# A recurrent kernel: VectorE's filler work in halves, the odd update split, silu and row statistics on ScalarE

**Trace summary.** How to read it: one execution, slowest core, us unless ns; L and a number is a source line. 1 busy time by engine, 2 the same in 40 slices (tenths; PEclk the granted TensorE clock), 3 DMA queues, 4 the chain that set the end, 5 groups by cost and what they waited for, 6 DMA issues and landing times.

```text
span 2643.6 us, 39815 instructions
## 1 busy us (share of the span) xinstructions
PE 2503.3 (95%) x10001; PEld 1302.1 (49%) x10001; DVE 2155.6 (82%) x9727; ACT 825.8 (31%) x1354; POOL 1275.2 (48%) x2485
## 2 busy tenths in 40 slices
PE   6899999999999999999999999999999999999986
PEld 3445554555554555544554554455545555555443
DVE  4688888888888888888888888888888888888875
ACT  3333223333223333223333233333223333223310
POOL 2355554455554455554455554455554455554442
PEclk8999999999999999999999999999999999999997
DMA  3111121122121122111122111122111122111112
GB/s 106 24 40 46 34 55 46 46 56 50 36 50 48 45 56 52 36 48 48 45 56 56 36 43 48 48 53 56 38 42 48 49 53 56 40 39 51 29 36 50
DMA packets 99778, 125.03 MB, mean 47 GB/s; under 512 B 32159, under 2 KB 48735, under 8 KB 99552
## 3 DMA queue, kind: packets, MB, share of 16 engines
q1 hardware_dynamic: 98912, 121.43, 18.6%
q10 hardware_dynamic: 640, 1.05, 0.2%
HBM read 71.96 MB, written 33.55 MB: 40 GB/s over the span
## 4 chain that ended last, share of the span: by engine, by line
DVE 53%; POOL 33%; issue 10%; PE 3%; DMA 0%; ACT 0%; POOLq 0%; SPq 0%; DVEq 0%
POOL dw L347 27%; DVE wq L710 14%; DVE dw L733 12%; DVE dw L720 7%; POOL ln L363 5%; DVE wT L737 4%; DVE bank L651 3%; DVE xnorm L657 3%; DVE sgT L696 3%; DVE xg L666 3%; DVE G L679 2%; DVE o L704 1%; PE bank L940 1%; DVE ys L687 1%; PE bank L880 0%
## 5 line engine op out<-in xcount | busy, mean ns | idle before, releaser
L347 POOL TENSOR_TENSOR dw<-q,minus_half 8x1 f32<-8x1 f32 x2048 | 1101.7, 538 | 1269.8 <-DVE wq L710 1255.9
L973 PEld LDWEIGHTS bank<-Mscan,wT 128*65 128x65 f32 x2046 | 217.3, 136 | 767.4 <-issue 761.3
L733 DVE SCALAR_TENSOR_TENSOR dw<-dw 8x128 f32<-8x128 f32 x1024 | 347.8, 340 | 219.7 <-POOL dw L347 203.5
L940 PE MATMUL bank<-xnorm,gateT 128*128 128x512 f32 x1024 | 506.1, 598 | 0.9 <-issue 0.9
L931 PE MATMUL bank<-xnorm,gateT 128*128 128x512 f32 x1024 | 504.6, 595 | 0.0
L973 PE MATMUL bank<-Mscan,wT 128*65 128x128 f32 x2046 | 410.3, 282 | 96.9 <-DVE wT L737 46.8
L710 DVE SCALAR_TENSOR_TENSOR wq<-dw 8x65 f32<-8x65 f32 x2048 | 443.5, 217 | 70.2
L923 PE MATMUL bank<-xnT,WT 128*128 128x512 f32 x1024 | 495.3, 594 | 0.0
L974 PE MATMUL bank<-Mscan,wT 128*65 128x128 f32 x2046 | 392.8, 274 | 0.0
L720 DVE SCALAR_TENSOR_TENSOR dw<-dw 8x64 f32<-8x64 f32 x1024 | 269.7, 263 | 130.9 <-POOL dw L347 125.6
L724 DVE SCALAR_TENSOR_TENSOR dw<-bank,dw 8x128 f32<-8x128 f32 x1024 | 342.5, 334 | 8.2 <-PE bank L974 8.0
(11 more groups left out here) (131 smaller groups left out, 2471.0 us busy)
## 6 DMA issues: line engine op xcount, KB each, us to landing
xc<-in_x SPq DMA_DIRECT2D x264, 128.0 KB, 2.7
out<-o SPq DMA_DIRECT2D x256, 128.0 KB, 2.3
xa<-in_x SPq DMA_DIRECT2D x248, 128.0 KB, 2.7
dw<-dtok SPq DMA_DIRECT2D x128, 96.0 KB
wtok<-dw SPq DMA_DIRECT2D x128, 33.0 KB
gateT<-in_gateT SPq DMA_DIRECT2D x1, 2048.0 KB
xa<-in_x ACTq DMA_DIRECT2D x8, 128.0 KB, 3.6
WT<-in_WT SPq DMA_DIRECT2D x1, 1024.0 KB, 6.9
```

What stands on the lines that cost most here:

```text
L347: nc.gpsimd.tensor_tensor(dw[0:B, t, CR:CR + 1], q[:], minus_half[0:B, 0:1], ALU.pow).then_inc(s["r_ready"], 1)
L733: V.scalar_tensor_tensor(out=dw[0:B, t, CD:CM2], in0=dw[0:B, before, CM:SLOT], scalar=dw[0:B, before, CR:CR + 1], in1=dw[0:B, t, CD:CM2], ...
L940: ins = mm(mbank["ig", m][:], gateT[:, k, H + P * m:H + P * m + P], xnorm[p][:, k, :], start=(k == 0), stop=(k == KH - 1))
L973: mm(scanP[0:WIDE, 0:2 * S], wT[:, 0:WIDE], Mscan[:, 0, :], start=True, stop=False)
```

**Timings so far.**

| what | before |
|---|---|
| time, median of 3 runs | 2645.11 us (2644.86 to 2647.88) |
| profiled execution | 2645.41 us, span 2643.6 us |
| VectorE busy | 2155.6 us (82%), 9727 instructions |
| GpSimd busy | 1275.2 us (48%) |
| ScalarE busy | 825.8 us (31%) |
| TensorE busy | 2503.3 us (95%), ends of matmuls modelled |
| granted TensorE clock | 0.988 |
| chain that ended last | VectorE 53%, GpSimd 33%, issue 10%, TensorE 3% |
| 512-wide conv taps on VectorE | 707 and 695 ns |

**Reference program.**

```python
def _layernorm(x, g, b):
    m = x.mean(-1, keepdims=True)
    v = ((x - m) ** 2).mean(-1, keepdims=True)
    return (x - m) / jnp.sqrt(v + EPS) * g + b
...
x_norm = x_norm + conv(x_norm)                       # 3 taps over time, by channel
gate_all = x_norm @ gate_w.T + gate_b
gate, input_gate = (gate_all[..., :H], gate_all[..., H:])
gate = jax.nn.sigmoid(gate)
Bm = x_norm * jax.nn.sigmoid(input_gate) @ B_w.T + B_b
Cm = x_norm @ C_w.T + C_b
A_bar = expm(dt_A * A)
def step(state, bc):
    b_t, c_t = bc
    s = state @ A_bar + b_t
    s = _layernorm(s, ln_st_g, ln_st_b)
    return (s, c_t * s)
...
ssm = ys @ D_w.T + D_b
s = ssm * gate
g = silu(ffn(xn))
x = x + s * g
```

**Modification.** Whole 512-wide operations on VectorE become two halves of 256, one placed in each step, even and odd ones alike. The odd step's 128-wide update becomes two of 64: w first, then squares and transpose, then a (with a new semaphore a_ready that the even step waits for). The silu, before a sigmoid on ScalarE and a product on VectorE, is one Silu on ScalarE. The gates' sigmoids become Tanh of half the argument, with 1 added in VectorE's product and the factor 0.5 put into the weights. The row statistics of chunks 3 and on, before eight bn_stats and four bn_aggr on VectorE, are four Copy and four Square activations with an accumulator on ScalarE. GpSimd's normalisation stands at steps 33 to 45, one operation a step.

```diff
-PE_O = range(28, 44)
+PE_O = range(30, 46)
-V_CONV = (3, 5, 7, 9, 11, 13, 17, 19)
-V_SILU = (6, 8, 12, 14, 16, 18, 20, 22)
-V_YS = 15
-V_SG = (21, 23, 25, 27)
-V_STATS = (26, 28, 30, 32, 34, 36, 38, 40)
-V_AGGR = 42
-V_XG = (29, 33, 37, 41)
-V_ADD = (35, 39, 43, 47)
-V_G = (49, 53, 57, 61)
-POOL_LN = (43, 43, 43, 44, 45, 46, 47, 48, 49, 50, 51, 52, 53)
+V_CONV = (3, 4, 5, 6, 7, 8, 9, 10, 11, 12, 13, 14, 17, 18, 19, 20)
+V_YS = (15, 16)
+V_SG = (21, 22, 23, 24, 25, 26, 27, 28)
+V_XG = (29, 30, 33, 34, 37, 38, 41, 42)
+V_ADD = (35, 36, 39, 40, 43, 44, 47, 48)
+V_G = (49, 50, 53, 54, 57, 58, 61, 62)
+POOL_LN = range(33, 46)
...
+            def row_means(n):
+                wait_for(act, "xa_in", 16 * B, n, 0)
+                wait_for(act, "ln_done", LN_OPS, n - 1, 3)
+                wait_for(act, "var_done", NJ, n - 3, 0)
+                for j in range(NJ):
+                    wait_for(act, "mean_done", NJ, n - 3, j)
+                    a_(unused[:], xa[:, j, :], ACT.Copy, scale=-1.0 / H,
+                       accum_out=sums[:, 0, j:j + 1]).then_inc(s["mean_done"], 1)
+
+            def row_vars(n):
+                for j in range(NJ):
+                    wait_for(act, "mean_done", NJ, n - 3, NJ)
+                    wait_for(act, "var_done", NJ, n - 3, j)
+                    a_(unused[:], xa[:, j, :], ACT.Square, bias=sums[:, 0, j:j + 1],
+                       accum_out=sums[:, 1, j:j + 1]).then_inc(s["var_done"], 1)
...
             def input_gate(c, m):
                 wait_for(act, "ig_mm", KH, c, m + 1)
-                a_(mbank["ig", m][:], mbank["ig", m][:], ACT.Sigmoid,
+                a_(mbank["ig", m][:], mbank["ig", m][:], ACT.Tanh, scale=0.5,
                    bias=v_("in_gate_b", m)).then_inc(s["igs_done"], 1)
...
-            def ffn_sigmoid(c, m):
-
+            def ffn_silu(c, m, p):
                 wait_for(act, "ffn_mm", KH, c, m + 1)
-                wait_for(act, "silu_done", 2 * KH, c, 2 * m - 2)
-                a_(sigf[:, m % 2, :], mbank["ffn", m][:], ACT.Sigmoid,
-                   bias=v_("ffn_b", m)).then_inc(s["sig_done"], 1)
+                if m == 0:
+                    wait_for(act, "sg_done", KH, c - 1, 0)
+                a_(G[p][:, m, :], mbank["ffn", m][:], ACT.Silu, bias=v_("ffn_b", m)).then_inc(s["silu_done"], 1)
...
-            def gate_sigmoid(c, m):
+            def gate_tanh(c, m):
                 wait_for(act, "gate_mm", KH, c, m + 1)
-                a_(mbank["gate", m][:], mbank["gate", m][:], ACT.Sigmoid,
+                a_(mbank["gate", m][:], mbank["gate", m][:], ACT.Tanh, scale=0.5,
                    bias=v_("gate_b", m)).then_inc(s["gates_done"], 1)
...
                     for k in range(KH):
                         copy_xnT(i + 1, k)
-                    for m in range(KH):
+                    if "S" in parts:
+                        row_means(i + 3)
+                    input_gate(i + 1, 0)
+                    if "S" in parts:
+                        row_vars(i + 3)
+                    for m in range(1, KH):
                         input_gate(i + 1, m)
...
-            def gated_x(c, m, p):
-                wait_for(dve, "igs_done", KH, c, m + 1)
-                if m == 0:
+            def gated_x(c, m, h, p):
+                if h == 0:
+                    wait_for(dve, "igs_done", KH, c, m + 1)
+                if m == 0 and h == 0:
                     wait_for(dve, "b_mm", 1, c, 0)
                     wait_for(dve, "xnorm_done", KH, c, KH)
-                V.tensor_tensor(xg[:, m, :], mbank["ig", m][:], xnorm[p][:, m, :],
-                                ALU.mult).then_inc(s["xg_done"], 1)
+                part = slice(TH * h, TH * (h + 1))
+                ins = V.scalar_tensor_tensor(out=xg[:, m, part], in0=mbank["ig", m][:, part], scalar=1.0,
+                                             in1=xnorm[p][:, m, part], op0=ALU.add, op1=ALU.mult)
+                if h:
+                    ins.then_inc(s["xg_done"], 1)
...
@@ even_step
                 wait_for(dve, "r_ready", CT, i, t)
+                wait_for(dve, "a_ready", PAIRS, i, t // 2)
...
@@ odd_step
-                V.scalar_tensor_tensor(out=dw[0:B, t, CD:CM2], in0=dw[0:B, before, CM:SLOT],
-                                       scalar=dw[0:B, before, CR:CR + 1], in1=dw[0:B, t, CD:CM2],
-                                       op0=ALU.mult, op1=ALU.add).then_inc(s["w_ready"], 1)
+                r = dw[0:B, before, CR:CR + 1]
+                V.scalar_tensor_tensor(out=dw[0:B, t, CD:CM], in0=dw[0:B, before, CM:CM2], scalar=r,
+                                       in1=dw[0:B, t, CD:CM], op0=ALU.mult, op1=ALU.add).then_inc(s["w_ready"], 1)
                 square_sum(i, t)
                 V.transpose(wT[0:32, 0:S], dw[:, t, CD:CM]).then_inc(s["wT_ready"], 1)
+                V.scalar_tensor_tensor(out=dw[0:B, t, CM:CM2], in0=dw[0:B, before, CM2:SLOT], scalar=r,
+                                       in1=dw[0:B, t, CM:CM2], op0=ALU.mult, op1=ALU.add).then_inc(s["a_ready"], 1)
```

More of the change, by code:

```diff
@@ L69 @@
 PE_C = range(60, 64)
-V_CONV = (3, 5, 7, 9, 11, 13, 17, 19)
-V_SILU = (6, 8, 12, 14, 16, 18, 20, 22)
-V_YS = 15
-V_SG = (21, 23, 25, 27)
-V_STATS = (26, 28, 30, 32, 34, 36, 38, 40)
-V_AGGR = 42
-V_XG = (29, 33, 37, 41)
-V_ADD = (35, 39, 43, 47)
-V_G = (49, 53, 57, 61)
-POOL_LN = (43, 43, 43, 44, 45, 46, 47, 48, 49, 50, 51, 52, 53)
+V_CONV = (3, 4, 5, 6, 7, 8, 9, 10, 11, 12, 13, 14, 17, 18, 19, 20)
[5 more added lines that the diff above has]
+POOL_LN = range(33, 46)
 PE_GATE_LAST = range(30, 46)
-V_G_LAST = (37, 41, 49, 53)
+V_G_LAST = (37, 38, 41, 42, 49, 50, 53, 54)
 PE_HALO = (0, 0, 1, 1)
@@ L132, in build @@
         mv = sb("mv", [P, NJ, 2])
+        sums = sb("sums", [P, 2, NJ])
+        unused = sb("unused", [P, H])
         ln = sb("ln", [P, 7, NJ])
@@ L139, in build @@
         xg = sb("xg", [P, KH, TOK])
-        sigf = sb("sigf", [P, 2, TOK])
         G = [sb(f"G{p}", [P, KH, TOK]) for p in range(2)]
@@ L168, in build @@
         names = """held consts bt_in gate_in weights_in halo_in xa_in xc_in dve_cleared pool_cleared pe_setup dve_setup halo_zeroed wprime_mm wprime_done bt_steps
-            p_ready r_ready w_ready q_ready wT_ready rest_ready
-            stats_done mv_done ln_done z_done zfill y_done halo_y t1_done conv_half xnorm_done xn_done xfill xnT_done
+            p_ready r_ready w_ready q_ready wT_ready rest_ready a_ready
+            stats_done mv_done mean_done var_done ln_done z_done zfill y_done halo_y t1_done conv_half xnorm_done xn_done xfill xnT_done
             ig_mm igs_done xg_done b_mm dT_done dfill dtok_done c_mm cT_done
-            ffn_mm sig_done silu_done gate_mm gates_done g_done
+            ffn_mm silu_done gate_mm gates_done g_done
             wr_done wrfill sn_done ys_done ssm_mm sg_done ofill o_done""".split() + OUT + D_IN + W_IN
@@ L193, in released @@
                 "o": lambda: ("o_done", NJ, i - 1, k + 1),
-                "ffn": lambda: ("silu_done", 2 * KH, i, 2 * k + 2),
+                "ffn": lambda: ("silu_done", KH, i, k + 1),
                 "gate": lambda: ("g_done", KH, i, k + 1),
@@ L350, in ln_op @@
             def ln_op(n, k):
-                mean, var = mv[:, :, 0], mv[:, :, 1]
+                if n < 3:
+                    m0, scale, var = mv[:, :, 0], (-1.0, 1.0), mv[:, :, 1]
+                else:
+                    m0, scale, var = sums[:, 0, :], (1.0, 1.0 / H), sums[:, 1, :]
                 nm, a, r1, both, rr, bx, bz = (ln[:, a, :] for a in range(7))
                 if k == 0:
-                    wait_for(pool, "mv_done", NJ, n, NJ)
+                    if n < 3:
+                        wait_for(pool, "mv_done", NJ, n, NJ)
+                    else:
+                        wait_for(pool, "var_done", NJ, n - 3, NJ)
                     wait_for(pool, "xn_done", NJ, n - 1, 0)
@@ L364, in ln_op @@
                 ins = [
-                    lambda: g.tensor_scalar(nm, mean, -1.0, None, ALU.mult),
-                    lambda: g.tensor_scalar(a, var, EPS, None, ALU.add),
-                    lambda: g.tensor_scalar(both, var, 1.0 + EPS, EPS * EPS, ALU.mult, ALU.add),
+                    lambda: g.tensor_scalar(nm, m0, scale[0], None, ALU.mult),
+                    lambda: g.tensor_scalar(a, var, scale[1], EPS, ALU.mult, ALU.add),
+                    lambda: g.tensor_scalar(both, var, scale[1] * (1.0 + EPS), EPS * EPS, ALU.mult, ALU.add),
                     lambda: half_power(a, r1, 0),
@@ L457, in copy_c @@
                 wait_for(act, "ys_done", 1, c - 1, 0)
-                a_(cT[p][:], mbank["c", 0][0:S, :], ACT.Identity, bias=sm("C_b")).then_inc(s["cT_done"], 1)
+                a_(cT[p][:], mbank["c", 0][0:S, :], ACT.Identity, bias=sm("C_b"), scale=0.5).then_inc(s["cT_done"], 1)
             def copy_dT(c):
@@ L504, in _ @@
             act.wait_ge(s["dve_cleared"], 1)
-            a_(sigf[0:1, 0, 0:1], ones[0:1, 0:1], ACT.Sigmoid)
+            a_(o[0:1, 0, 0:1], ones[0:1, 0:1], ACT.Silu)
```

(142 more changed lines are left out.)

**Predicted.** The prediction took the kernel as bound by its step-by-step recurrence through VectorE and GpSimd. Counting 0.11 us a pair over 1,024 pairs gave 113 us, so 2645 becomes 2532 us, 8 times in 10 between 2485 and 2590.

**After the run.** The edit saved 3.3% of the run time.

The changed kernel takes 2556.97 us (median of 4 runs, 2556.1 to 2560.55), against 2644.99 us before in the same session. The ratio is 0.9665, with a 95% interval of 0.9651 to 0.9678, or 88 us less. The span of the profiled execution went from 2643.6 to 2555.8 us, with the granted TensorE clock at 0.988 in both, near the 2.4 GHz level.

The account below looks back on a forecast made before the run.

Parts of the forecast that it names:

- the wide update in the loop, the other half behind the transpose: Odd step on VectorE: 64-wide update (0.20 us) replaces the 128-wide (0.35 us); other 64 columns go into GpSimd's time.
- a half fits beside the second part of the split update: Odd step on VectorE: halved filler, estimated at 0.33 us, follows the 0.20 us second update, within 1.13 us in all.
- The rival that the forecast named: VectorE overruns GpSimd's power by 0.15 us a step, statistics come late; pairs stay 2.48, about 2670 us; slower 0.10.
- the pair of 1.33 + 1.10 us: Kernel before, pair with filler: odd step 1.33 us, paced by VectorE; even step 1.10 us, paced by GpSimd's loop.
- 2.23 where all fits: Pair of steps after the change: about 2.23 us instead of 2.43 where all work fits.
- a lighter odd step of 1.13: Odd step after the change: 1.13 us of VectorE with the narrow update, the second update and a half.
- The 2.43 us of a pair before: Kernel before: a pair of steps with filler takes 2.43 us by the chain of waits.
- slips that don't hide: VectorE and GpSimd nearly full in each step, so 0.11 us a pair is counted rather than 0.20.
- to pay for the extra instructions: Sums for silu and statistics leave VectorE, offsetting the added instructions; ScalarE was 31% busy.
- late with the statistics: Part of the slower case: ScalarE's statistics reach GpSimd's normalisation late; pairs stay at 2.48, about 2670 us; slower 0.10.

**Why the prediction was right, with two terms mis-sized.**

The forecast was 2532 us (2485 to 2590), faster with 0.86. The kernel takes 2557 us: faster, inside the range, with 88 us gained where 113 were forecast.

**The main cause: the narrow odd update shortens the loop.** Each step waits for the one before through w, its sum of squares on VectorE and the power on GpSimd. The odd step's update had 128 columns in that loop and now has 64. Counted from one power on GpSimd to the next, the odd step went from 1.25 to 1.18 us. With the odd update alone made whole again the changed kernel takes 2620.9 us, 64 us more, and its odd steps are 1.25 us again. The forecast had this step right: the wide update in the loop, the other half behind the transpose. With the split and the halves both undone the kernel takes 2632.5 us; the halves take that to 2620.9, and the split, on top of them, to 2557.0.

**The halves make room for it, and bring little by themselves.** "Halves" are VectorE's filler operations, 256 columns in each step instead of 512 in the odd ones. In the kernel before, a whole operation of VectorE and GpSimd's power ended together: VectorE's next update started at 1318.56 us, when the power, started at 1317.97, had been done for 0.05 us. The second half of the update, 0.17 us behind the transpose, would have pushed the whole operation past the power. With the split and whole operations the kernel takes 2716.1 us, slower than before; with halves and the wide update it takes 2620.9 where whole operations and the wide update take 2632.5. The forecast that a half fits beside the second part of the split update was right, with nothing to spare: in the kernel after, behind half a conv tap, the next update starts at 1323.20 and the power, started at 1322.63, takes 0.55. The rival that the forecast named, an overrun of GpSimd's power by 0.15 us a step, didn't come, but it is what the whole operations did with the split: 0.20 us in such a step (1.39 against 1.19).

The Trainium skill's page "Perfetto Trace Analysis", in "Optimizing Scalar/DVE Operations", says both that grouping into larger operations can help throughput on a saturated engine and that breaking instructions up may let work complete sooner where the engine isn't saturated but causes bubbles on others. The runs here agree with the second: with the wide update, halves raised VectorE's busy time from 1968.6 to 2091.5 us, and the kernel became 12 us shorter.

**What failed: the pair of 1.33 + 1.10 us, and from it 2.23 where all fits.** The forecast read from the chain that VectorE's whole operation makes the odd step 1.33 us long and GpSimd's loop the even one 1.10, so that a lighter odd step of 1.13 would save 0.20 us a pair. The 2.43 us of a pair before was right, but not its parts. The chain of waits clips an operation that starts before the one in front of it has ended: it shows the even update from 1318.63 on, with 0.20 us. On the timeline of the kernel before that update starts earlier and takes longer (the power on GpSimd first):

```profile
1317.97 0.54 POOL L347 TENSOR_TENSOR dw<-q,minus_half 8x1 f32<-8x1 f32 x1 [0.71 <-DVE wq L710]
...
1317.99 0.64 DVE L666 TENSOR_TENSOR xg<-bank,xnorm 128x512 f32<-128x512 f32 x1
1318.56 0.26 DVE L720 SCALAR_TENSOR_TENSOR dw<-dw 8x64 f32<-8x64 f32 x1
```

Counted from power to power, the odd step takes 1.25 us and the even one 1.18, with a whole operation of 0.64 us in the odd step or without (behind a whole conv tap, 0.70 us, the even one takes 1.24). So I was wrong that VectorE's whole operation paced the odd step, and the even step's loop was never 1.10: from update to update it is 1318.56 to 1319.73, 1.17 us. A narrow update in each step gives 2 x 1.18 = 2.36 us a pair, not 2.23; the saving is 0.07 where I counted 0.20. I then cut it to 0.11 for slips that don't hide. Of those there are few: the measured pair is 75.94 / 32 = 2.37 us, 0.085 less than 78.65 / 32 = 2.46. The two errors offset one another, so that the forecast came as near as it did in part by luck.

**The work moved to ScalarE** was to pay for the extra instructions. With silu and row statistics moved, and neither split nor halves, VectorE's busy time falls from 2155.6 to 1968.6 us, and the kernel takes 2632.5 us, 11 us less than before. By the trace those 11 us come from GpSimd's normalisation, which in this kernel is dealt out at one operation a step and had three in one step before (longest step there 1.30 us instead of 1.65); the steps that silu and the statistics had left stayed as long. No run had the move without the new dealing, nor the split and the halves with silu and statistics still on VectorE, so whether the move was needed to make room stays open. ScalarE, at 39% now, wasn't late with the statistics, as I had feared it might be: the operation of GpSimd that waits for them (L369) shows 0.0 us of idle time before it.

**TensorE isn't the new limit, though the chain says 66%.** Its queue is full for some 38 us of a chunk (in the chain, from 1338.6 to 1376.3 us), and yet the steps there take some 1.18 us as elsewhere, but for the one of 1.41 us at the end of that stretch, which costs some 7 us in 32 chunks and stayed when TensorE had less to do. With 8 of the input gate's 16 matmuls left out of each chunk but the first, 6.9 us of TensorE a chunk, the kernel took 2560.9 us, and the chain showed TensorE with 25%. The Trainium skill's page "Perfetto Trace Analysis", in "Identifying the Most-Contended Engine", says that TensorE's headroom is judged by the share of the peak FLOPs that it reaches and by the busy share of its weight loads, and not by matmul busy time. The weight loads' 51% here agrees in so far as less TensorE work gained nothing; it hides that the queue has no gap in a part of each chunk.

**What to carry to other kernels.**

In a recurrence across engines, measure the loop from one event to the same event a step later (here the starts of GpSimd's powers) before pricing a change: that gives the shortest step that a better dealing of filler work alone can reach. Take columns that the next link doesn't need out of the loop and put them behind it, but only together with smaller filler pieces: the same split was worth -64 us with halves and +84 us with whole operations. When two paths take nearly the same time, a chain's shares tell which of them was behind at the end, not what removing work from it would bring.

**What the runs showed that I had not expected.**

- Neighbouring instructions of VectorE can overlap by some 0.07 us: in the lines of VectorE above, the whole product lasts from 1317.99 to 1318.63, and the next update starts at 1318.56. Durations added one behind another overstate a step, and a clipped one in the chain understates its instruction (0.20 against 0.26 us).
- TensorE carries each of the program's float32 matmuls as two instructions, 0.43 us each at 512 columns behind one another (0.86 for the pair), while the groups' mean gives 595 ns for one: the recorded intervals overlap, and a busy share of 97% was not a limit.
- Silu, Tanh, Copy, Square and Identity went side by side on ScalarE with one table load (1283 ns) in the whole execution. A row sum costs more than its activation: 633 ns for the Copy with 191 for the reading of its accumulator, and 719 with 187 for the Square.
